# Decay factor moved from K's eviction to V's, K's bias and maximum in bf16, and a new order of the first units

**Profiler page.** How to read it: one execution, slowest core, us unless ns; L and a number is a source line. 1 busy time by engine, 2 the same in 40 slices (tenths; PEclk the granted TensorE clock), 3 DMA queues, 4 the chain that set the end, 5 groups by cost and what they waited for, 6 DMA issues and landing times.

```text
span 2117.1 us, 30548 instructions; the slowest of 8 cores (2112.3 to 2117.1 us)
## 1 busy us (share of the span) xinstructions
PE 2051.5 (97%) x9850; PEld 950.8 (45%) x10049; DVE 1818.0 (86%) x2155; ACT 1929.8 (91%) x1168; POOL 166.7 (8%) x291
## 2 busy tenths in 40 slices
PE   5899999999999999999999999999999999999999
PEld 2344444444444444444444444444444444444444
DVE  4577789898988888988998888989988999989897
ACT  4699999999999999999899899999999999899896
POOL 1200000000000000001000000000000112121110
PEclk9899999999999999999999999999999999999999
DMA  9991244244443344338624545455445659788763
GB/s 212 201 193 62 70 123 122 85 130 120 120 117 95 121 124 122 108 114 175 142 101 149 153 146 156 153 156 153 151 158 155 174 182 236 201 220 223 208 182 109
DMA packets 150527, 313.49 MB, mean 148 GB/s; under 512 B 76386, under 2 KB 76514, under 8 KB 146146
## 3 DMA queue, kind: packets, MB, share of 16 engines
q1 hardware_dynamic: 110770, 176.25, 27.7%
q0 software_dynamic: 39600, 135.28, 26.3%
HBM read 253.82 MB, written 74.97 MB: 155 GB/s over the span
## 4 chain that ended last, share of the span: by engine, by line
PE 74%; DVEq 10%; DVE 5%; ACT 4%; DMA 3%; issue 3%; ACTq 0%; POOL 0%; POOLq 0%; SPq 0%
PE kvb L987 23%; PE pp L520 13%; PE kvb L1015 7%; PE pp L505 6%; PE ps_o L505 6%; DVEq L404 5%; PE pp L987 5%; PE pp L968 3%; ACT pln L366 3%; PE pp L1015 3%; PE kvb L1001 2%; DVE wdec L405 2%; DVEq L529 2%; PE ps_o L968 2%; DMA wv_bf<-wv 2%
## 5 line engine op out<-in xcount | busy, mean ns | idle before, releaser
L366 ACT ACTIVATE pln<-gi,bi,sc 128x2048 uint16<-128x2048 bf16 x870 | 1765.3, 2088 | 115.0 <-DVE wdec L405 114.1
L405 DVE TENSOR_TENSOR wdec<-wdec,pln 128x2048 uint16<-128x2048 uint16 x903 | 1106.1, 1225 | 136.9 <-ACT pln L366 59.9
L987 PE MATMUL kvb<-xown,wring 128*128 128x512 bf16 x2249 | 502.5, 379 | 2.7
L520 PE MATMUL pp<-wv_bf,xmid 128*128 128x512 bf16 x1508 | 347.4, 381 | 16.4 <-ACT vbuf L539 14.8
L987 PEld LDWEIGHTS kvb<-xown,wring 128*128 128x128 bf16 x2304 | 223.3, 98 | 262.9
L520 PEld LDWEIGHTS pp<-wv_bf,xmid 128*128 128x128 bf16 x1536 | 148.9, 98 | 202.3 <-issue 26.5
L1015 PE MATMUL kvb<-w3r,hT 128*128 128x512 bf16 x801 | 198.2, 379 | 0.7
L337 POOL DMA_DIRECT2D gi<-gidx x110 | 62.4, 567 | 1574.2 <-ACT pln L366 931.5
L505 PE MATMUL pp<-wk_bf,xmid 128*128 128x512 bf16 x748 | 171.5, 379 | 1.1
L505 PE MATMUL ps_o<-wk_bf,xmid 128*128 128x512 bf16 x748 | 171.3, 379 | 1.1
L520 PE MATMUL pp<-wv_bf,xown 128*128 128x512 bf16 x501 | 120.0, 389 | 6.0 <-DMA wv_bf<-wv 3.2
(11 more groups left out here) (115 smaller groups left out, 1491.8 us busy)
## 6 DMA issues: line engine op xcount, KB each, us to landing
gi<-gidx POOLq DMA_DIRECT2D x110, 512.0 KB, 4.3
wring<-wh SPq DMA_DIRECT2D x86, 512.0 KB, 3.9
wh<-wdec POOLq DMA_DIRECT2D x67, 512.0 KB, 4.9
xt<-xb SPq DMA_DIRECT2D x32, 1024.0 KB, 6.6
wh<-wdec SPq DMA_DIRECT2D x60, 512.0 KB, 3.2
w3r<-wh SPq DMA_DIRECT2D x41, 512.0 KB, 9.5
gi<-gidx SPq DMA_DIRECT2D x19, 512.0 KB, 8.7
wk_bf<-wk POOLq DMA_DIRECT2D x16, 512.0 KB, 29.1
```

The lines of the kernel that those rows point to most:

```text
L366: scalar.activation(out[:], gi[k % 2][:].bitcast(BF16), AF.Abs, bias=bi8[:, p : p + 1], scale=sc8[:, p : p + 1]).then_inc(s_pl, 1)
L405: vector.tensor_tensor(wdec[k % 2][:], wdec[k % 2][:], pln[(7 * k + m) % NS][:], ALU.min).then_inc(s_mn, 1)
L520: i = tensor.matmul(pp[1][:], xT(t, dc), wv_bf[:, j, dc, :], start=(dc == 0), stop=(dc == DC - 1))
L987: i = tensor.matmul(bank[g % 6][:], wring[k % 3][:, dc * 128 : (dc + 1) * 128], xown[:, dc, h2 * 512 : (h2 + 1) * 512], start=(dc == 0), s ...
```

**Starting point.**

| quantity | value |
|---|---|
| time, median of 3 runs | 2115.23 us (2115.19 to 2115.89) |
| profiled execution, its own time / span | 2118.66 / 2117.1 us |
| PE busy | 2051.5 us (97%) |
| ACT busy | 1929.8 us (91%) |
| DVE busy | 1818.0 us (86%) |
| PE busy from 0 to 40 / 40 to 80 us of the span | 17.31 / 27.35 us |
| DMA share from 0 to 40 / 40 to 80 us | 0.90 / 1.02 |

**Task.**

```
xn   = layernorm(x)                                   # x: 2 x 4096 x 2048
Q, K = relu(xn Wq + bq) * decay, relu(xn Wk + bk) * decay;  V = xn Wv + bv
KV   = sum over rows of K^T V per head;  Ksum = sum over rows of K
attn = (Q KV) / (Q Ksum + 1e-6) Wo + bo
ffn  = (silu(xn lut[gate]) * (xn lut[up])) lut[down]  # lut: 16 values, weights are indices
y    = x + attn + ffn
```

**Patch.** V's eviction multiplies by the row's decay factor, and K's no longer does. K's bias sum goes straight to the bf16 tile, and the maximum with zero is taken in place there; the 129th column of V's buffer holds the factor instead of 1. Wv's first block no longer waits for x tile 2, x tiles 4 to 7 wait for its third quarter, x tile 8 is loaded later, and the second Wk block waits for x tile 4. The first eight units are ordered anew on ScalarE, VectorE and TensorE, with another schedule of planes. The first three weight tiles of the gate stage are issued earlier in SyncE's program.

```diff
         if u >= 4:
-            n += 2 if u < 6 else (4 if u % 5 == 0 else 3)
+            n += 1 if u < 7 else (4 if u % 5 == 0 else 3)
...
-PL_PRO = 6
+PL_PRO = 8
...
             eng.wait_ge(s_t, 2 * t + 2)
-            if t < 4:
+            if t < 2:
...
             for dc in range(DC):
+                if nxt is not None and dc == 8:
+                    own_pe(tensor, nxt)
                 if u == 0 and dc % 4 == 0:
                     tensor.wait_ge(s_wk0[dc // 4], 16)
-                if nxt is not None and dc == 8:
-                    own_pe(tensor, nxt)
...
                     tensor.wait_ge(s_wv0[dc // 4], 16)
-                if nxt is not None and dc == 8:
+                if nxt is not None and dc == 4:
...
             kb = kbank[u % 3] if u < 8 else kpair[u % 2]
             vector.wait_ge(s_k, u + 1)
-            vector.tensor_tensor(ktmp[:], kb[:], bk_bf[:, j * 512 : (j + 1) * 512], ALU.add)
-            vector.drain()
             if u >= 2:
                 vector.wait_ge(s_kv, u - 1)
-            vector.tensor_scalar(kbuf[u % 2][:], ktmp[:], 0.0, dk_sb[:, t : t + 1],
-                                 ALU.max, ALU.mult).then_inc(s_ke, 1)
+            vector.tensor_tensor(kbuf[u % 2][:], kb[:], bk_bf[:, j * 512 : (j + 1) * 512], ALU.add)
+            if u < 32 or j < 2:
+                vector.tensor_copy(vbuf[u % 2][:, :, 128], dk_sb[:, t : t + 1].to_broadcast([128, 4]))
+            vector.drain()
+            vector.tensor_scalar(kbuf[u % 2][:], kbuf[u % 2][:], 0.0, None, ALU.max).then_inc(s_ke, 1)
 
         def v_evict(scalar, u):
             scalar.wait_ge(s_v, u + 1)
             if u >= 2:
                 scalar.wait_ge(s_kv, u - 1)
-            scalar.copy(vbuf[u % 2][:, :, 0:128],
-                        pp[1][:].rearrange("p (a b) -> p a b", a=4)).then_inc(s_ve, 1)
+            if u == 0:
+                scalar.wait_ge(s_dk, 16)
+            t = unit(u)[0]
+            scalar.activation(vbuf[u % 2][:, :, 0:128], pp[1][:].rearrange("p (a b) -> p a b", a=4),
+                              AF.Copy, scale=dk_sb[:, t : t + 1]).then_inc(s_ve, 1)
...
-                    sync.wait_ge(s_wk0[2 * t - 3], 16)
                     sync.dma_start(out=xts[t][:], in_=xb[t * 128 : (t + 1) * 128, :]).then_inc(s_x[t], 16)
-                dec_idx(sync, 1)
-                sync.dma_start(out=bq_sb[:], in_=bq).then_inc(s_bq, 16)
-                sync.dma_start(out=epc_sb[:], in_=epc).then_inc(s_ep, 16)
-                for t in range(4, OT + 1):
+                sync.wait_ge(s_wv0[2], 16)
+                for t in range(4, OT):
                     sync.wait_ge(s_xn, 2 * (t - 3))
-                    sync.dma_start(out=xts[x_slot(t)][:],
-                                   in_=xb[t * 128 : (t + 1) * 128, :]).then_inc(s_x[x_slot(t)], 16)
+                    sync.dma_start(out=xts[t % 4][:],
+                                   in_=xb[t * 128 : (t + 1) * 128, :]).then_inc(s_x[t % 4], 16)
+                    if t == 4:
+                        dec_idx(sync, 1)
                 kd = 0
                 for u in range(4, NU):
                     p, r = OT + (u - 28) // 4, (u - 28) % 4
+                    if u == 12:
+                        sync.dma_start(out=bq_sb[:], in_=bq).then_inc(s_bq, 16)
+                        sync.dma_start(out=epc_sb[:], in_=epc).then_inc(s_ep, 16)
+                        sync.wait_ge(s_xn, 10)
+                        sync.dma_start(out=xts[0][:],
+                                       in_=xb[OT * 128 : (OT + 1) * 128, :]).then_inc(s_x[0], 16)
...
+                    if kd == KF:
+                        sync.wait_ge(s_kvs, 1)
+                        for k in range(3):
+                            wh_done(sync, k)
+                            sync.dma_start(out=wring[k][:], in_=wh[k, :, :]).then_inc(s_wr[k], 16)
...
-                for i in range(2):
-                    gpsimd.memset(vbuf[i][:, :, 128:129], 1.0)
...
-                gpsimd.wait_ge(s_x[2], 16)
                 for c in range(4):
                     gpsimd.dma_start(out=wv_bf[:, 0, 4 * c : 4 * c + 4, :],
                                      in_=wv[0, :, c * 2048 : (c + 1) * 2048]).then_inc(s_wv0[c], 16)
...
                     if j == 1:
-                        gpsimd.wait_ge(s_x[1], 32)
+                        gpsimd.wait_ge(s_x[0], 32)
...
-                for t in range(4):
-                    ln_root(scalar, t)
-                    ln_norm_act(scalar, t)
-                    if t >= 2:
-                        scalar.wait_ge(s_sc8, 1)
-                        dec_act(scalar, t)
-                    own_evict_a(scalar, t)
-                    own_evict_b(scalar, t)
...
+                scalar.wait_ge(s_sc8, 1)
+                dec_act(scalar, 2)
+                ln_root(scalar, 2)
+                ln_norm_act(scalar, 2)
+                ln_root(scalar, 3)
+                own_evict_a(scalar, 2)
+                ln_norm_act(scalar, 3)
+                dec_act(scalar, 3)
+                own_evict_a(scalar, 3)
+                dec_act(scalar, 5)
+                v_evict(scalar, 0)
+                dec_act(scalar, 6)
                 ln_root(scalar, 4)
+                v_evict(scalar, 1)
                 ln_norm_act(scalar, 4)
-                dec_act(scalar, 4)
-                v_evict(scalar, 0)
+                v_evict(scalar, 2)
+                dec_act(scalar, 7)
...
+                for t in range(2):
+                    ln_stats(vector, t)
+                    ln_scale(vector, t)
                 dec_code(vector, 0)
-                ln_stats(vector, 2)
-                ln_scale(vector, 2)
+                for t in (2, 3):
+                    ln_stats(vector, t)
+                    ln_scale(vector, t)
+                    if t == 2:
+                        dec_dve(vector, 2)
                 vector.wait_ge(s_bk0, 16)
                 vector.wait_ge(s_dk, 16)
                 k_evict(vector, 0)
-                ln_stats(vector, 3)
...
-                v_mm(tensor, 0, 4)
+                v_mm(tensor, 0)
                 v_mm(tensor, 1)
                 kv_mm(tensor, 0)
                 v_mm(tensor, 2)
                 kv_mm(tensor, 1)
-                v_mm(tensor, 3, 5)
+                v_mm(tensor, 3, 4)
                 kv_mm(tensor, 2)
                 for u in range(4, NU):
...
-                    k_mm(tensor, u)
-                    v_mm(tensor, u, u + 2 if u < 6 else None)
+                    k_mm(tensor, u, u + 1 if u < 7 else None)
+                    v_mm(tensor, u)
```

More of the change, by code:

```diff
@@ L107 @@
 KA = tile_at(PL_A[NU - 7]) + 2
+KF = tile_at(PL_Q[20])
 def gi_sync(k):
@@ L199, in build @@
         bk_bf = sb(esA, "bk_bf", [128, D], BF16)
-        ktmp = sb(esA, "ktmp", [128, 512], F32)
         esA.close()
@@ L650, in _ @@
                     dec_out(sync, kd)
+                    if kd == KF:
[3 more added lines that the diff above has]
+                            sync.dma_start(out=wring[k][:], in_=wh[k, :, :]).then_inc(s_wr[k], 16)
                     kd += 1
-                for k in range(NG):
-                    ic, m = divmod(k, 2)
+                for k in range(3, NG):
                     wh_done(sync, k)
[L655 to L662, removed]
+                    p = k - 3
+                    if p % 2 == 0:
+                        sync.wait_ge(s_g, 2 * (p // 2) + 2)
+                    else:
+                        sync.wait_ge(s_u, 2 * (p // 2) + 2)
                     sync.dma_start(out=wring[k % 3][:], in_=wh[k, :, :]).then_inc(s_wr[k % 3], 16)
-                    if k >= 12 and k % 8 == 4 and (k - 12) // 8 < OT:
-                        oT_dma(sync, (k - 12) // 8)
+                    if k >= 13 and k % 8 == 5 and (k - 13) // 8 < OT:
+                        oT_dma(sync, (k - 13) // 8)
                 n3 = 0
@@ L767, in _ @@
                 scalar.wait_ge(s_cst, 1)
-                for t in range(4):
-                    ln_root(scalar, t)
-                    ln_norm_act(scalar, t)
-                    if t >= 2:
-                        scalar.wait_ge(s_sc8, 1)
-                        dec_act(scalar, t)
-                    own_evict_a(scalar, t)
-                    own_evict_b(scalar, t)
+                ln_root(scalar, 0)
+                ln_norm_act(scalar, 0)
+                own_evict_a(scalar, 0)
+                own_evict_b(scalar, 0)
+                ln_root(scalar, 1)
+                ln_norm_act(scalar, 1)
+                own_evict_a(scalar, 1)
+                own_evict_b(scalar, 1)
+                scalar.wait_ge(s_sc8, 1)
[10 more added lines that the diff above has]
+                dec_act(scalar, 6)
                 ln_root(scalar, 4)
+                v_evict(scalar, 1)
                 ln_norm_act(scalar, 4)
-                dec_act(scalar, 4)
-                v_evict(scalar, 0)
+                v_evict(scalar, 2)
+                dec_act(scalar, 7)
+                ln_root(scalar, 5)
                 own_evict_a(scalar, 4)
```

(39 more changed lines are left out.)

**Effect.** Run time stayed within half a per cent, down by 0.23%.

The changed kernel takes 2111.03 us (median of its runs) beside 2115.78 us for the kernel before, run on the same chips: a ratio of 0.9977, 95% interval 0.9968 to 0.9986. It is faster by 4.75 us; 13 us were forecast.

The account below looks back on a forecast made before the run. The prediction took transfers to bound the start, ScalarE and TensorE nearly level to the end of K/V, and the decode as last releaser at the end: 2115.2 - 14 - 3 + 4 = about 2102 us, range 2091 to 2114.

Parts of the forecast that it names:

- 14 us won at the start: Start: V's first product 14 us earlier, as Wv's first block no longer waits for x tile 2; carried to unit 8.
- 3 won in K/V: From unit 8 to K/V's end: VectorE's shorter second step on bf16 frees plane buffers ScalarE waits for; 3 us.
- 4 lost at the end: End: two planes fewer decoded when K/V ends, a deficit later stages keep; two of 2,089 ns, about 4 us.
- late x tiles behind Wv: Start: later x tiles come beside the second Wk block and may give a little of the gain back; 14 us kept.
- its rival: Units 4 to 7: late x tiles cost TensorE the 14 us gained, two planes remain; about 2119 us; slower 0.09.
- The scale factor should cost ScalarE about what the copy did: K/V, V's eviction on ScalarE: scaling by the factor costs about the same as the plain copy, 570 ns.

**Why the prediction was right about the direction and wrong about the size.**

The forecast added up 14 us won at the start, 3 won in K/V and 4 lost at the end. The runs give about 6 at unit 32, 5.9 and 6.4. So most of what is missing from the forecast is missing at the start, where 8 of the 14 us were gone by unit 32; the end took 2.4 more than was counted, and K/V gave 2.9 more.

The main cause of the small gain is the deficit at the end, which the forecast named and priced too low. The new schedule has two decoded planes fewer when the down projection begins, and that gives back about 6 us of some 12 us that the new start and the evictions win. With the two planes put back in the gate stage, and nothing else, the changed kernel took 2105.9 us, half a per cent under the kernel before (ratio 0.9949); with two planes taken out of the kernel before, it took 5.7 us more.

- The forecast took 14 us for V's first product and carried all of them to unit 8. This is the step that failed. V's first eviction did come 12 to 13.5 us earlier (at 52.0 us; at 65.55 in the kernel before, and at 64.5 and 63.85 in two further kernels with the old start, which differ from it only in the evictions or in the gate stage's schedule), but only 8 us were left at unit 9 (from 117.7, where those two begin it) and about 6 at unit 32. (The start at 122.56 us that the forecast put at unit 8 was unit 9's, and on the core that began it latest.) The forecast named late x tiles behind Wv as the way the gain could go, and priced them at "a little" in its sum; its rival, in which they take back all 14 us, had the right place and too much loss (its 2119 us also leave out the 3 us of K/V; with them it would be 2116). In the trace it isn't the transfer. In unit 5 TensorE waits 2.0 us, then 0.5 us, for the normalised x tile 6, for which ScalarE had stood idle for 5.42 us, because VectorE takes that tile's statistics only behind decode work and evictions. The timeline of VectorE after, around that wait (start us, us, line, operation, count, idle time before):

```profile
67.00 2.54 DVE L405 TENSOR_TENSOR wdec<-wdec,pln 128x2048 uint16<-128x2048 uint16 x2
69.63 0.75 DVE L380 TENSOR_SCALAR wdec<-gi,swi 128x1024 int32<-128x1024 int32 x1
70.47 0.81 DVE L383 TENSOR_SCALAR wdec<-wdec,hi,lo 128x2048 uint16<-128x2048 uint16 x1
71.35 1.22 DVE L405 TENSOR_TENSOR wdec<-wdec,pln 128x2048 uint16<-128x2048 uint16 x1
72.50 0.68 DVE L452 COPY xown<-kvb 128x1024 bf16<-128x1024 bf16 x1
73.10 2.46 DVE L417 BATCH_NORM_STATS2 st<-xt 128x6 f32<-128x512 f32 x4
```

  and what waited for it, on ScalarE and on TensorE:

```profile
76.02 0.29 ACT L411 ACTIVATE sdev<-mv,lneps 128x1 f32<-128x1 f32 x1 [5.42 <-DVEq L420]
```

```profile
78.53 0.62 PE L463 MATMUL ps_t<-eye_sb,xn 128*128 128x128 bf16 x8 [2.00 <-ACT xn L438]
79.66 1.01 PE L463 MATMUL kvb<-eye_sb,xn 128*128 128x128 bf16 x8 [0.51 <-ACT xn L438]
```

  No idle time stands before the statistics at 73.10 us, so the tile was there and VectorE came to it late. The wait of 2.0 us stands on all eight cores. It is the larger part of the 4 us lost between the first eviction and unit 9; besides, one x tile's 16 small transposes, which the kernel before had done earlier, now fall into this time (64, where 48 stood). This is read from the trace; no run took it apart.

  Between units 9 and 32 another 2 us go: the chain there runs through an index tile whose transfer took 16.5 us, while the weight blocks filled the queues (DMA share 0.97 to 1.04 between 80 and 160 us in both kernels). Behind it TensorE waits once, for 2.3 us, for V's eviction. Over the eight cores this transfer took 14.3 to 16.5 us and the wait 0 to 2.3, the longer the one the longer the other; in the kernel before and the two further ones with the old order the longest such transfer took 10.1 to 11.6 us and TensorE didn't wait there on any core. With the old evictions and the new order this loss was there too, so it belongs to the order; which of its parts makes the transfer longer wasn't tried.

- The two planes were forecast at 4 us, by their 2,089 ns each. The decode did end 3.6 us later against the start of the down projection. What was missing is the clock: behind a wait of 4.9 us TensorE was granted 0.57 of its clock, and from the last merge to the last matmul it took 16.85 us where it had taken 14.1. The kernel before, with two planes fewer and nothing else, showed the same (a clock of 0.59, and 15.65 us). The Trainium skill, page "TensorE: Matmul & The Clock Gate", section "What's actually happening", says that the clock falls to its lower level after idling and returns with activity; the 0.57 behind the wait and the 1.00 in the next 4 us agree.

- K/V from unit 32 on was forecast at 3 us and gave 5.9; with the evictions alone it gave 4.8, so that part by itself is worth as much as the whole change (2111.3 us alone, beside 2116.9). The order alone, with the evictions of before, shortened this stretch by 2.2 us too, and why isn't known. The mechanism was the one named: a shorter step on VectorE (486 to 294 ns) lets ScalarE wait less for merges, 28.0 us falling to 19.8 in the 500 us window, and TensorE less for V's eviction, 14.9 us falling to 10.9 over the stretch. With VectorE's copy of the factor left out from unit 32 on as well, the stretch was another 2.65 us shorter. Only the size was too low.

- "The scale factor should cost ScalarE about what the copy did" was wrong: 570 ns became 675. It cost little here because ScalarE spends it out of its idle time: with V's plain copy back and the factor on K in place, the stretch was only 1.45 us shorter, and a part of that may be VectorE's, which did about 25 ns less a unit there. The Trainium skill, page "ScalarE: Activation LUTs", section "What ACT_TABLE_LOAD costs", puts about 93 ns on each operand that is read per partition; the 105 ns measured here are near it.

By stages from unit 9 on, with 117.7 for the old start: -8.0 + 2.2 - 5.9 - 0.1 + 6.4 = -5.4 us, beside the measured -4.75.

**What to carry to other kernels.**

Where a schedule ties background work to foreground progress, count what is still undone when the foreground stops waiting for it: an early gain can fall due as a late wait, and here moving two planes into a stage with room brought back 5 to 6 us. A wait before the last stretch is to be priced with the clock that follows it, not only with its own length. And an earlier first product is worth only what its followers can take up, so carry it through each engine's order up to the first steady unit before it goes into a sum.

**What the runs showed of the hardware.**

- An idle time of 1.0 to 1.3 us of TensorE left its clock at full in three kernels; one of 4.6 to 5.0 us was followed by a granted clock of 0.50 to 0.65 over about 4 us in five (on the slowest core of each). Between them, an idle time of 2.0 us and one of 0.2 to 0.5 just behind it, in the changed kernel at 76 to 80 us, were followed by 0.63 to 0.73 over 4 us on five cores and by the full clock on three.
- A plain copy of 128x512 from PSUM on ScalarE took 570 ns (the trace has it as CAST), the same with a scale per partition 675 (ACTIVATE).
- VectorE's step on 128x512 took 486 ns from fp32, 294 in place in bf16 with a maximum alone, and 353 in place in bf16 with maximum and product by a factor per partition.
- A 512 KB index tile's transfer took 16.5 us when it was issued at 138.65 us in the changed kernel, with a DMA share of 0.97 from 120 to 160 us, and 3.9 to 4.3 us between 160 and 200 us, with a share of 0.18.
